# A token-routed expert layer: the gates' store on another queue, one tile's lookup moved forward, and shorter register reads

## The edit

Three edits:

- SyncE issues the store of the gates, behind the weight chunks 0 to 3 and before the wait for tile 0's rows; ScalarE no longer waits for `s_comb`.
- Tile 3 (the fourth) is looked up before the tile loop: VectorE's `lookup(3)` stands behind `slot_steps(4, 0)`, TensorE's `slot_table(3, 1)` behind `tile_transpose(0)`, GpSimd's `gather(3)` behind the gate gathers of tiles 0 and 1.
- TensorE reads 6 experts' numbers every 4 tiles, at t = 8, 12, ..., 68, where it read 18 every 16.

```diff
 SyncE
             for i in range(4):
                 load_chunk(i)
+            sp_.wait_ge(s_comb, 2)
+            sp_.dma_start(comb_v, comb.rearrange("p (b n) -> p b n", b=B)).then_inc(s_combst, 16)
 
             sp_.wait_ge(s_gh[0], 16)
 GpSimd
             for t in range(2):
                 gather_gates(t)
+            gather(3)
             gp.wait_ge(s_init, 16 * B)
...
-                if t + 3 < TILES:
+                if 0 < t < TILES - 3:
                     gather(t + 3)
 ScalarE
             for b in (6, 7):
                 for g in range(2):
                     half_rows(b, g)
-            act.wait_ge(s_comb, 2)
-            act.dma_start(comb_v, comb.rearrange("p (b n) -> p b n", b=B)).then_inc(s_combst, 16)
 TensorE
             tile_transpose(0)
 
+            slot_table(3, 1)
+
-            es = [0] * 10
...
-                if t % 16 == 8:
+                if t >= 8 and t % 4 == 0:
                     if t == 8:
                         pe.wait_ge(s_et, 1)
-                    es = expert_numbers(pe, rtile[0:1, t:t + 18])
-                i = (t - 8) % 16 if t >= 8 else t
-                e2, e1, e0 = es[i], es[i + 1], es[i + 2]
+                    es = expert_numbers(pe, rtile[0:1, t:t + 6])
+                e2, e1, e0 = es[t % 4], es[t % 4 + 1], es[t % 4 + 2]
...
                 products(1, tile(t), e0, tile(t - 1), e1)
-                if t < 2:
+                if t == 1:
                     slot_table(t + 3, (t + 3) % 2)
 VectorE
             slot_steps(4, 0)
+            at = lookup(3, at)
             rank_starts()
...
-                    at = lookup(t + 3, at)
-                    if t == 1:
+                    else:
+                        at = lookup(t + 3, at)
                         slot_steps(5, 1)
```

More of the change, by code:

```diff
@@ L768, in _ @@
                 products(1, tile(t), e0, tile(t - 1), e1)
-                if t < 2:
+                if t == 1:
                     slot_table(t + 3, (t + 3) % 2)
             t = TILES - 1
-            i = (t - 8) % 16
-            e2, e1, e0 = es[i], es[i + 1], es[i + 2]
+            e2, e1, e0 = es[t % 4], es[t % 4 + 1], es[t % 4 + 2]
             products(0, None, e0, t - 2, e2, yhalf=1)
```

## What the kernel has to compute

```
h = layernorm(x) * ln_g + ln_b                     # x: (8, 512, 256)
h = (h - mean over time) * rsqrt(var over time)
h = h * gamma[subject] + beta[subject]             # from a small style network
h_flat = h.reshape(-1, 256)                        # 4096 tokens
probs = softmax(h_flat @ router_w)                 # 8 experts
gates, idx = top_k(probs, 2);  gates /= gates.sum(-1)
hid  = relu(einsum('nd,edf->nef', h_flat, exp_w1) + exp_b1)     # 1024 hidden units
eout = einsum('nef,efd->ned', hid, exp_w2) + exp_b2
out = x + sum over the two chosen experts of gate * eout
```

## Where the time went without the edit

| | |
|---|---|
| median of 3 runs | 486.89 us (486.43 to 487.52) |
| the profiled execution's own time | 489.18 us |
| its span in the trace | 487.3 us |
| TensorE busy | 453.5 us, 93% |
| VectorE busy | 401.3 us, 82% |
| ScalarE busy | 276.2 us, 57% |
| GpSimd busy | 289.6 us, 59% |
| mean granted TensorE clock | 0.97 |

### One profiled run, no edit

The page is one execution under the profiler, slowest core; times in us unless marked ns, Lnnn a source line. Parts: engine busy times, 40 slices in busy tenths (PEclk is TensorE's granted clock), DMA queues, the critical chain, the costliest instruction groups (busy, mean ns, idle before and its releaser), DMA issues.

```text
span 487.3 us, 16155 instructions
## 1 busy us (share of the span) xinstructions
PE 453.5 (93%) x5712; PEld 417.2 (86%) x5712; DVE 401.3 (82%) x1442; ACT 276.2 (57%) x840; POOL 289.6 (59%) x254
## 2 busy tenths in 40 slices
PE   7848848999999999999999999999999999999994
PEld 4744538898999999989999998999999989999993
DVE  5977868899889888988888888888898877877752
ACT  2438726655666565556656555665655655455442
POOL 1740033666666766667676667666766666666543
PEclk8759988999999999999999999999999999999999
DMA  8941674354434544443444444444444233333323
GB/s 319 399 159 44 246 250 123 79 115 96 90 88 92 119 89 97 93 89 89 98 112 92 97 91 89 88 93 115 93 96 93 45 47 49 53 47 54 48 35 34
DMA packets 33999, 51.72 MB, mean 106 GB/s; under 512 B 7312, under 2 KB 24992, under 8 KB 33664
## 3 DMA queue, kind: packets, MB, share of 16 engines
q0 software_dynamic: 15904, 18.92, 23.9%
q1 hardware_dynamic: 16304, 31.08, 19.6%
q10 hardware_dynamic: 1712, 0.69, 0.5%
HBM read 36.75 MB, written 18.11 MB: 113 GB/s over the span
## 4 chain that ended last, share of the span: by engine, by line
PE 80%; DVE 7%; DMA 5%; issue 3%; ACT 2%; POOL 2%; ACTq 0%; SPq 0%; POOLq 0%; DVEq 0%
PE bank L728 36%; PE bank L735 35%; PE bank L676 3%; DMA out_rows<-yout,tok 2%; PE bank L670 1%; DMA par<-in_params 1%; DVE tns L828 1%; PE bank L532 1%; PE bank L580 1%; PE bank L541 1%; DMA hg<-h_rows,tok 1%; DMA h_rows<-wlo 1%; DVE bns L804 1%; ACT wlo L420 1%; ACT hid L472 1%
## 5 line engine op out<-in xcount | busy, mean ns | idle before, releaser
L472 ACT ACTIVATE hid<-bank,par 128x128 f32<-128x128 f32 x564 | 161.4, 368 | 166.0 <-PE bank L728 165.7
L728 PE MATMUL bank<-hThi,whi 128*128 128x128 f16 x1136 | 189.0, 220 | 7.3 <-DVE hTlo L1189 4.3
L728 PE MATMUL bank<-hTlo,whi 128*128 128x128 f16 x1136 | 189.0, 220 | 0.0
L728 PE MATMUL bank<-hThi,wlo 128*128 128x128 f16 x1136 | 157.0, 220 | 0.0
L735 PE MATMUL bank<-whi,hidlo 128*128 (+1 forms) x568 | 154.9, 273 | 0.0
L735 PE MATMUL bank<-whi,hidhi 128*128 (+1 forms) x568 | 154.9, 273 | 0.0
L735 PE MATMUL bank<-wlo,hidhi 128*128 (+1 forms) x568 | 154.8, 273 | 0.0
L334 POOL DMA_INDIRECT out_rows<-yout,tok x71 | 115.5, 1626 | 42.9 <-issue 23.7
L319 POOL DMA_INDIRECT hg<-h_rows,tok x71 | 82.7, 1165 | 94.7 <-DVE tok L1173 93.6
L728 PEld LDWEIGHTS bank<-hThi,whi 128*128 (+1 forms) x1136 | 111.4, 98 | 15.2 <-DVE hTlo L1189 5.5
L728 PEld LDWEIGHTS bank<-hTlo,whi 128*128 (+1 forms) x1136 | 111.4, 98 | 5.5
(11 more groups left out here) (175 smaller groups left out, 487.4 us busy)
## 6 DMA issues: line engine op xcount, KB each, us to landing
stage<-in_exp_w SPq DMA_DIRECT2D x64, 256.0 KB, 2.8
whi<-in_x SPq DMA_DIRECT2D x8, 512.0 KB, 8.2
out_rows<-in_x SPq DMA_DIRECT2D x8, 512.0 KB, 16.2
h_rows<-wlo SPq DMA_DIRECT2D x8, 512.0 KB, 3.9
hg<-h_rows,tok POOLq DMA_INDIRECT x71, 3.5
gt<-gate_rows,tok POOLq DMA_INDIRECT x71, 2.5
out_rows<-yout,tok POOLq DMA_INDIRECT x71, 3.9
b2row<-in_exp_b SPq DMA_DIRECT2D x1, 1024.0 KB, 21.1
```

Of the source, the lines that this page charges most:

```text
L472: ins = S(hid32[:, par, c * P:(c + 1) * P], bk_hid[half][:, (c - 4 * half) * P:(c - 4 * half + 1) * P], ACT.Relu, bias=vcol[:, bass.ds(e * ...
L728: hid_ins = MM(o, lhs[w, k], h[:, par, k * P:(k + 1) * P], start=(n == 0), stop=(n == 3 * KD - 1))
```

## A guess before measuring

TensorE bounds the kernel, VectorE as full beside it from 92 on; TensorE loses time at the hand-over and register loads. Gains 3.9 + 1.5 = 5.4 us, from 486.89 to 481.5 us; range 479.3 to 485.0.

## Timing with the edit

Run time went down by 1.1%.

The changed kernel takes 481.71 us (median of 4 runs, 481.22 to 482.84), the kernel before 486.66 (485.83 to 487.52). The ratio is 0.9892, with a 95% interval of 0.9865 to 0.9918: 5.3 us less by the ratio, 4.95 by the medians. The same kernel timed again on another occasion had the same ratio, 0.9892 (0.9871 to 0.9913). Forecast were 481.5 us and 5.4 us less.

A forecast was written before the change was run, and what follows sets the result against it.

The forecast's parts named there:

- The store: ScalarE before tile 0: without the gates' store it converts weight chunks as they land; first product 2.25 us earlier, at 69.8.
- the wait of 8.00 us: ScalarE's idle time ahead of four weight conversions, until GpSimd finished the gates; brought to its queue by the gates' store.
- The lookup: VectorE before its first split: tile 3's lookup fills 1.16 us idle; tile 1's split 3.3 us earlier, tile 3's rows not awaited.
- Gain of parts 1 and 2: Hand-over to the tiles: store and lookup moves together bring TensorE and VectorE to their full stretch 3.9 us earlier.
- The register loads: TensorE from tile 8 on: 16 loads of 6 registers lose 1.9 us where four of 18 lost 3.5; gain 1.5 us.
- the rule: TensorE's register loads: each costs its length plus 0.52 us, less 1.32 us of matmuls issued before it.
- SyncE's row: SyncE's load of 8 registers, 1.04 us, from which TensorE's six-register load was interpolated as 0.92 us.
- nothing is lost: Bound for TensorE's six-register loads: at 0.81 us each they cost nothing, gain 3.5 us.
- The sum: Whole kernel: 3.9 us at the start plus 1.5 us at register loads, 5.4 us less, giving 481.5 us.
- The slower rival: TensorE's sequencer: a load costs 0.81 us whatever its length, 16 times; 5.6 us slower, 492.5 us; chance 0.07.
- the in-between case: TensorE's register loads: six registers take 1.15 to 1.25 us; 1 us faster overall, 485.9 us; chance 0.06.
- The clock: TensorE's clock falls in the pause before the first product and returns as long after it as now; VectorE's chain sets the times.

The follow-up runs named there:

- p1_store: The kernel before with only the gates' store moved from ScalarE to SyncE; ratio 0.9966 to the kernel before.
- store_on_act_late: The changed kernel with the gates' store still issued by ScalarE, but behind its first four weight conversions; ratio 0.9892 to the kernel before.
- p2_lookup: The kernel before with only tile 3's lookup, slot table and gather moved forward; ratio 0.9967 to the kernel before.
- p12_handover: The kernel before with the gates' store moved and tile 3 looked up earlier, TensorE's register loads unchanged; ratio 0.9941 to the kernel before.
- no_warm18: The changed kernel without the last 12 of 18 warm-up products ahead of tile 0's transposes; ratio 0.9878 to the kernel before.
- before_look: The kernel before, unchanged, profiled a second time and not timed; 24.80 us from the first slot table to tile 5's.
- p3_loads: The kernel before with only TensorE's register loads changed, 6 numbers every 4 tiles for 18 every 16; ratio 0.9938 to the kernel before.
- loads18_every4: The changed kernel with each of TensorE's 16 loads reading 18 numbers (14 in the last), 6 of them used; ratio 1.012 to the kernel before.

## Looking back

### Why the prediction was right, and where its steps were off

- **The store.** Right: ScalarE converts chunks as they land, and the first product moves by 2.25 us in the sum, 2.9 in the first comparison, to 69.79 in p1_store (forecast 69.8). The mechanism is shown by p1_store, and that it is the wait and not the queue by store_on_act_late. The forecast says that what counts is the wait of 8.00 us; of these 4.22 remain in the changed kernel, as a wait for the first chunk.
- **The lookup.** Right in its chain: the idle 1.16 us filled, tile 3's gather at 71.53 (11.3 us behind the first slot table; the forecast's 73 to 74.5 are 11.6 to 13.1, so it came a little earlier), no wait at its transposes, tile 5's slot table next, by 0.77 us. Shown by p2_lookup and p12_handover.
- **Gain of parts 1 and 2, "3.9 us".** Mis-sized: 2.9 us, by p12_handover. Each step was taken from one execution whose hand-over was 0.9 us above the mean of three, with the stores of `h_rows` landing late in it; the steps were against that one, the result is against the usual one. Taken as a place and not as a gain, the step was right: 25.98 less 3.9 is 22.1, and the profiles with both edits have a mean of 22.2. The forecast bounded its unknown prices and left this spread out.
- **The register loads, "0.92 us ... 0.12 us ... gain 1.5 us".** Mis-sized: the rule (length plus 0.52 less 1.32), drawn from 18 registers, held to 0.02 us for 6 and for 10 but for the last load of ten (of the 16 loads of 18, half lost 0.1 less), but the length of the six-register load did not. The step that failed is the choice of SyncE's row: between that row (8 registers, 1.04 us) and TensorE's own the line gave 0.92, and it is 0.82, VectorE's value, the end taken as "nothing is lost". TensorE's four lengths (6, 10, 14 and 18 registers) lie on 0.065 us a register. The gain is 2.6 to 3.0 us: 3.0 timed and by the stops themselves (3.4 less 0.4), 2.6 and 2.7 by the stretches of the traces.
- **The sum.** Two errors of 1.0 and 1.1 to 1.5 us with opposite signs. 481.5 against 481.71 was good luck in part; the range of 479.3 to 485.0 was not.
- **The slower rival** (a load costs the same whatever its length) would have needed 1.26 us for six registers and is out. So is the in-between case with 1.15 to 1.25: the trace has 0.82. The Trainium skill (Runtime: NRT & Kernel Launch, Instruction fetch mechanics) gives some 200 ns a register, an estimate of 1.2 us for six. The trace does not bear it out: 0.82 us, and 0.065 a register. The page speaks of registers loaded from HBM, and these come from SBUF. The Trainium skill's floor of about 600 ns for such a load (DMA: Bandwidth & Descriptors, Latency and other measured facts) is near VectorE's 0.56 us for one register; ScalarE's single register took 0.48 in the kernel before. It is no cost on TensorE here, since 0.80 us of each load lie beneath products already issued.
- **The clock,** taken to fall, stayed full in one profile of the changed kernel and fell in the other. By no_warm18 a half clock that ends early did not matter, as the forecast said; for one that ends late that stays open.
- **A reading.** The forecast has VectorE's slot steps of tile 5 end at 86.53; by the row at 86.00 it is 86.61. Nothing hangs on the 0.08 us.

### What to carry to other kernels

Ask of a DMA issue not what it costs but what its wait holds up behind it in the same program. Moved behind work that is ready, it cost nothing that the times show here, on either engine. A load of registers cost TensorE only what exceeded the work that its sequencer had issued ahead: find that cover from one stop (here 0.80 us), and make the loads short enough to stay under it; here sixteen short ones lost a ninth of what four long ones did. And before working a sum out of one profile, look whether its stretch is a usual one.

### What the runs showed that was not expected

- The stretch from the first slot table to tile 5's, identical up to there in before, before_look and p3_loads, took 24.45 to 25.98 us, and GpSimd's first gather, which waits for the stores of `h_rows`, came 1.0 to 1.1 us later in the longest than in the other two.
- TensorE waits 1.87 us for tile 1's rows in the changed kernel, a wait that the forecast did not have. VectorE was nearly full meanwhile (2.83 of 3.00 us between 68 and 71), and in the second profile of the same kernel, without the wait, the hand-over is no shorter.
- One 128 KB store of gates landed 6.4 us after its issue behind four weight chunks on SyncE's queue, and 2.2 us after it ahead of them. Its reader waited 3.80 us. Whether the order in the queue or the amount of data under way did it was not tried.
- The stops of loads18_every4 alternate: 0.8 us at tiles 16 and 24, 0.7 us at 12 and 20, and so on. Why was not tried.
